# One kernel, two layers: first operands of three stages read one stage earlier, layer 1's constants queued behind x, the last statistics and stores reordered

## What was changed

Before the last stores of `norm_and_qkv`, SyncE reads the first q, k and v of attention. Before the last stores of `attention0`, it reads the first weights and the first x of layer 1. At the end of `linear_attention`, it reads the first two pairs of projection operands, into the front of the image buffer `rows_of_x`. These buffers and their semaphores now live across stages. In `linear_attention` the constants (mask, pointwise weights) and the first tap bands are issued after the x loads of samples 2, 3 and 4, no longer before that of sample 2; VectorE makes the pointwise blocks after sample 6; GpSimd's edge clearing waits for `inside` and no longer for these blocks. In `project_and_normalise` VectorE computes the last affine ahead of the last add of the first pass, ScalarE takes the last square root ahead of the last normalisation of that pass, and the second pass's stores go out by channel tile (512 KB) in place of by sample (1 MB).

```diff
                         sp.dma_start(dst, stage[u % STAGES][:]).then_inc(stored[u % STAGES], 16)
+                        if not nxt and u == 7:
+                            for i in range(STAGES):
+                                sp.wait_ge(stored[i], 16 * b * UNITS // STAGES)
+                            sp.dma_start(keep["q_pair"][:, 0:N], io["qk_scr"][0, 0]).then_inc(keep["q_in"], 16)
+                            sp.dma_start(keep["k_pair"][:, 0:N], io["qk_scr"][0, 4]).then_inc(keep["q_in"], 16)
+                            sp.dma_start(keep["v_in"][:], io["v_scr"][0]).then_inc(keep["v_read"], 16)
                 pairs(sp, body)
...
         identb = sb("identb", [P, P], BF16)
-        qf = sb("q_pair", [P, WIDE])
-        kf = sb("k_pair", [P, WIDE])
+        qf, kf, vf = keep["q_pair"], keep["k_pair"], keep["v_in"]
         qa = [sb(f"q_int{i}", [P, N], BF16) for i in range(4)]
         ka = [sb(f"k_int{i}", [P, N], BF16) for i in range(4)]
-        vf = sb("v_in", [P, NB, C])
         va = [sb(f"v_int{i}", [P, NB, HEADS0, VA], BF16) for i in range(2)]
...
-                load_pair(0, 0, 0)
-                load_v(0)
                 load_pair(0, 1, 1)
...
                 samples(sp, body)
+                for i in range(2):
+                    sp.wait_ge(out_st[i], 48 * (B - 1) * 4 + 48)
+                sp.dma_start(keep["w_qkv1"][:], io["w_qkv1"][:, 0:P].rearrange("(t p) o -> p t o", p=P)).then_inc(keep["first_in"], 16)
+                sp.dma_start(keep["x_pair"][0][:, 0], io["x1_high"][0]).then_inc(keep["first_in"], 16)
+                sp.dma_start(keep["x_pair"][0][:, 1], io["x1_low"][0]).then_inc(keep["first_in"], 16)
                 for m in range(8):
...
-                pool.wait_ge(blocks, 1)
+                pool.wait_ge(edges_ready, 1)
                 for c in range(TBUF):
...
-                load_w(0)
-                load_x1(0, 0)
-                sp.dma_start(ident[:], io["ident"]).then_inc(consts_in, 16)
-                sp.dma_start(mask[:], io["head_mask"]).then_inc(consts_in, 16)
+                sp.dma_start(ident[:], io["ident"]).then_inc(ident_in, 16)
                 load_x1(0, 1)
-                for q in range(8):
-                    h, l, g = q // 4, q // 2 % 2, q % 2
-                    dst = slice(32 * (2 * h + l) + 16 * g, 32 * (2 * h + l) + 16 * g + 16)
-                    src = slice(32 * (2 * g + l) + 16 * h, 32 * (2 * g + l) + 16 * h + 16)
-                    sp.dma_start(pwc[dst], io["w_pw"][src]).then_inc(consts_in, 16)
-                    sp.dma_start(turned_mask[dst], io["head_mask"][src, P:VK]).then_inc(consts_in, 16)
-
-                for c in range(TBUF):
-                    load_taps(c)
                 for u in range(UN):
...
                             load_x1(m // B, m % B)
+                        if u == 0 and b == 2:
+                            sp.dma_start(mask[:], io["head_mask"]).then_inc(consts_in, 16)
+                            for q in range(8):
+                                h, l, g = q // 4, q // 2 % 2, q % 2
+                                dst = slice(32 * (2 * h + l) + 16 * g, 32 * (2 * h + l) + 16 * g + 16)
+                                src = slice(32 * (2 * g + l) + 16 * h, 32 * (2 * g + l) + 16 * h + 16)
+                                sp.dma_start(pwc[dst], io["w_pw"][src]).then_inc(consts_in, 16)
+                                sp.dma_start(turned_mask[dst], io["head_mask"][src, P:VK]).then_inc(consts_in, 16)
+                            for c in range(TBUF):
+                                load_taps(c)
                         if u % 3 == V:
...
+                sp.wait_ge(x_ready, ring["conv", UN - 1, CHUNKS - 1] + 1)
+                n = back_no["back", 1, HT - 1, 0]
+                for i in (n - 1, n):
+                    sp.wait_ge(a_stored[i % 2], 32 * (i // 2 + 1))
+                ah_in, al_in = projection_rows(keep)
+                for i in range(2):
+                    part = slice(i * HALF, (i + 1) * HALF)
+                    sp.dma_start(ah_in[i], io["att_high"][0, :, :, part]).then_inc(keep["att_in%d" % i], 16)
+                    sp.dma_start(al_in[i], io["att_low"][0, :, :, part]).then_inc(keep["att_in%d" % i], 16)
+
             @block.tensor
...
                         pe.wait_ge(w_split, u + 1)
-                    pe.wait_ge(x1_in[m % 2], 32 * (m // 2 + 1))
+                    if m == 0:
+                        pe.wait_ge(keep["first_in"], 48)
+                    else:
+                        pe.wait_ge(x1_in[m % 2], 32 * ((m + 1) // 2))
                     for half in range(2):
...
                     if u == 0 and b == 0:
-                        pe.wait_ge(consts_in, 18 * 16)
+                        pe.wait_ge(ident_in, 16)
                     pe.wait_ge(act_evac, act_no["qkv", u, b] + 1)
...
                 def weights(u):
-                    act.wait_ge(w_in, 16 * (u + 1))
+                    if u == 0:
+                        act.wait_ge(keep["first_in"], 48)
+                    else:
+                        act.wait_ge(w_in, 16 * u)
                     nc.scalar.activation(w32[:], w32[:], ACT.Copy, scale=W_SCALE).then_inc(w_scaled, 1)
...
                     nc.vector.memset(inside[32 * g:32 * (g + 1), 0:2], float(1 - g % 2))
-                    nc.vector.memset(inside[32 * g:32 * (g + 1), 2:4], float(g % 2))
+                    last = nc.vector.memset(inside[32 * g:32 * (g + 1), 2:4], float(g % 2))
+                last.then_inc(edges_ready, 1)
                 weights(0)
-                dve.wait_ge(consts_in, 18 * 16)
-                for u in range(UN):
-                    last = nc.vector.tensor_tensor(
-                        pwb[:, u, :].rearrange("p (h d) -> p h d", d=D1),
-                        pwc[:, u, :].unsqueeze(1).broadcast_to([P, HPT, D1]),
-                        turned_mask.unsqueeze(2).broadcast_to([P, HPT, D1]), ALU.mult)
-                last.then_inc(blocks, 1)
+                def point_blocks():
+                    dve.wait_ge(consts_in, 17 * 16)
+                    for u in range(UN):
+                        last = nc.vector.tensor_tensor(
+                            pwb[:, u, :].rearrange("p (h d) -> p h d", d=D1),
+                            pwc[:, u, :].unsqueeze(1).broadcast_to([P, HPT, D1]),
+                            turned_mask.unsqueeze(2).broadcast_to([P, HPT, D1]), ALU.mult)
+                    last.then_inc(blocks, 1)
+
                 dve.wait_ge(cleared, 1)
...
                                     weights(u + 1)
+                                if u == 0 and b == 6:
+                                    point_blocks()
                             elif key[0] == "prod":
...
         w32, wh, wl = projection_weights(keep)
-        ah = [sb(f"att_high_in{i}", [P, KT, HALF], FP16) for i in range(2)]
-        al = [sb(f"att_low_in{i}", [P, KT, HALF], FP16) for i in range(2)]
+        ah, al = projection_rows(keep)
         ring = [sb(f"x1_in{i}", [P, CP, N])[:] for i in range(XT - 2)] + [t.rearrange("p (a t) o -> p a (t o)", a=2) for t in w32]
...
                     part = slice((i % 2) * HALF, (i % 2 + 1) * HALF)
-                    sp.dma_start(ah[k % 2][:], io["att_high"][i // 2, :, :, part]).then_inc(att_in[k % 2], 16)
-                    sp.dma_start(al[k % 2][:], io["att_low"][i // 2, :, :, part]).then_inc(att_in[k % 2], 16)
-
-                load_att(0)
-                load_att(1)
+                    sp.dma_start(ah[k % 2], io["att_high"][i // 2, :, :, part]).then_inc(att_in[k % 2], 16)
+                    sp.dma_start(al[k % 2], io["att_low"][i // 2, :, :, part]).then_inc(att_in[k % 2], 16)
+
                 sp.dma_start(gamma[:], io["bn_gamma"]).then_inc(consts_in, 16)
...
                                              ACT.Copy, scale=1.0 / W_SCALE).then_inc(y_made, 1)
-                    if p == 1 and i % 2 == 1:
+                    if p == 1 and i % 2 == 1 and i < ITEMS - 1:
                         normalise(0, i // 2)
                 deviation(1)
+                normalise(0, B - 1)
                 for b in range(B):
...
                     if i == ITEMS - 1:
+                        affine(p)
                         if p == 1:
                             add(0, B - 1)
-                        affine(p)
                     elif p == 1 and i % 2 == 1:
...
                 for b in range(B):
-                    store(1, b)
+                    for c in range(CP):
+                        pool.wait_ge(added, CP * (B + b) + c + 1)
+                        dst = io["out"][b].rearrange("(t p) n -> p t n", p=P)[:, CP + c, :]
+                        pool.dma_start(dst, y[1][:, b, c]).then_inc(stored[b % 2], 16)
                 for i in range(2):
-                    pool.wait_ge(stored[i], 16 * B)
+                    pool.wait_ge(stored[i], 16 * (B // 2 + CP * B // 2))
...
         keep["bn_part"] = sb("bn_part", [P, CT, 2 * B, 6])
```

(35 more changed lines are left out.)

## The computation

```python
x = randn(8, 512, 32, 32)
# layer 0
h = group_norm(x, gn_w, gn_b)
q, k, v = split(qkv_w @ h + qkv_b)            # 8 heads of 64
q, k, v = fake_quant(q), fake_quant(k), fake_quant(v)   # min and max of the whole tensor
a = softmax((q * s).T @ (k * s)) @ v
x = x + proj_w @ a + proj_b
# layer 1
qkv = w_qkv @ x                               # 64 heads of 8
qkv_ms = concat(qkv, pointwise(depthwise5x5(qkv)))
vk = [v, 1] @ relu(k).T ;  out = vk @ relu(q) ;  out = out[:-1] / (out[-1:] + 1e-15)
out = w_proj @ out
out = (out - mean(out)) * rsqrt(var(out) + 1e-5) * bn_gamma + bn_beta   # over batch and pixels
x = out + x
```

## Baseline

| what | value |
|---|---|
| median of three runs | 3827.09 us (3820.64 to 3830.72) |
| profiled execution, its own time | 3827.92 us |
| its span | 3825.8 us |
| TensorE matmul busy | 3422.8 us, 89% |
| VectorE busy | 2088.4 us, 55% |
| ScalarE busy | 1601.5 us, 42% |
| GpSimd busy | 1308.6 us, 34% |
| hardware DMA queue, moved | 537.44 MB |

### Its profile

How to read it: one execution, slowest core, us unless ns; L and a number is a source line. 1 busy time by engine, 2 the same in 40 slices (tenths; PEclk the granted TensorE clock), 3 DMA queues, 4 the chain that set the end, 5 groups by cost and what they waited for, 6 DMA issues and landing times. The chain is left out here.

```text
span 3825.8 us, 73036 instructions
## 1 busy us (share of the span) xinstructions
PE 3422.8 (89%) x29584; PEld 2056.7 (54%) x29584; DVE 2088.4 (55%) x2904; ACT 1601.5 (42%) x1585; POOL 1308.6 (34%) x1053
## 2 busy tenths in 40 slices
PE   6999967888888888889699999999999999969995
PEld 2444423444444444445367776776667676744442
DVE  5666658787877888788212544264326432551123
ACT  4232316766767767677222333233223322321123
POOL 4010117887878888789200011001100110010001
PEclk9999988999999999999899999999999999989998
DMA  5333231112123121221587667767766777626697
GB/s 196 134 144 126 99 139 51 56 46 106 57 88 108 46 105 52 89 90 45 177 272 281 249 229 247 269 261 237 263 231 262 246 262 243 223 90 213 211 326 276
DMA packets 233579, 654.63 MB, mean 171 GB/s; under 512 B 23028, under 2 KB 111732, under 8 KB 205608
## 3 DMA queue, kind: packets, MB, share of 16 engines
q1 hardware_dynamic: 203440, 537.44, 40.5%
q0 software_dynamic: 29456, 112.21, 7.7%
q10 hardware_dynamic: 360, 0.37, 0.0%
HBM read 479.69 MB, written 169.86 MB: 170 GB/s over the span
## 5 line engine op out<-in xcount | busy, mean ns | idle before, releaser
L587 POOL TENSOR_TENSOR exp_lo<-exp 128x1024 bf16<-128x1024 f32 x512 | 1017.5, 2016 | 212.0 <-ACT exp L843 210.9
L898 DVE TENSOR_REDUCE max_parts<-ps_s 128x1 f32<-128x512 f32 x1024 | 654.9, 682 | 197.5 <-PE ps_s L678 190.0
L843 ACT ACTIVATE exp<-ps_x,score_scale 128x1024 f32<-128x1024 f32 x512 | 559.2, 1109 | 130.3 <-PE ps_x L700 121.9
L1253 PE MATMUL ps_x<-x_pair,w_qkv_high 128*128 128x512 f16 x1536 | 461.9, 383 | 32.8 <-DMA x_pair<-x_low 29.8
L678 PE MATMUL ps_s<-k_int,q_int 128*128 128x512 bf16 x1024 | 358.7, 400 | 84.9 <-DVE max_parts L898 54.3
L1284 PE MATMUL ps_x<-rows_of_x,tap_band 64*64 64x256 f32 x7680 | 425.8, 379 | 0.9 <-issue 0.9
L1476 DVE STREAM_TRANSPOSE conv<-conv_of_x 128x1024 f32<-128x1024 f32 x96 | 185.0, 1928 | 397.6 <-ACT conv_of_x L1410 395.7
L700 PE MATMUL ps_x<-q_int,k_int 128*128 128x512 bf16 x1024 | 320.7, 396 | 80.3 <-ACT x_high_stage L818 40.6
L1464 DVE STREAM_TRANSPOSE rows_of_x<-qkv 128x1024 f32<-128x1024 f32 x96 | 190.3, 1982 | 359.4 <-ACT qkv L1368 245.7
L1284 PEld LDWEIGHTS ps_x<-rows_of_x,tap_band 64*64 64x64 f32 x7680 | 318.5, 132 | 104.8 <-issue 3.3
L716 PE MATMUL ps_o<-v_int,exp 128*128 128x65 bf16 x4096 | 328.5, 196 | 38.0 <-DVE o_t L929 33.0
(11 more groups left out here) (160 smaller groups left out, 5297.5 us busy)
## 6 DMA issues: line engine op xcount, KB each, us to landing
x_pair<-x_high SPq DMA_DIRECT2D x96, 1024.0 KB, 5.1
x_pair<-x_low SPq DMA_DIRECT2D x96, 1024.0 KB, 8.2
tap_band<-tap_table_scr SPq DMA_DIRECT2D x384, 170.0 KB, 3.4
qk_scr<-qkv_stage SPq DMA_DIRECT2D x64, 512.0 KB, 2.6
k_relu_t_scr<-k_relu_t POOLq DMA_DIRECT2D x64, 512.0 KB, 7.3
k_relu_t_back<-k_relu_t_scr SPq DMA_DIRECT2D x64, 512.0 KB, 7.8
att_high_in<-att_high_scr SPq DMA_DIRECT2D x32, 1024.0 KB, 6.0
att_low_in<-att_low_scr SPq DMA_DIRECT2D x32, 1024.0 KB, 8.3
```

What stands on the lines that cost most here:

```text
L587: nc.gpsimd.tensor_tensor(ex_lo[j][:], ex[j][:], ex[j][:].bitcast(BF16)[:, 1::2], ALU.subtract).then_inc(lo_made, 1)
L843: nc.scalar.activation(ex[j][:], flat(xslot(b, key, first)[:]), ACT.Exp, scale=keep["score_scale"][:]).then_inc(x_evac, 1)
L898: nc.vector.tensor_reduce(part[h % 2][:, u // 2, u % 2:u % 2 + 1], ps_s[u % 2][:], AX.X, ALU.max).then_inc(s_max, 1)
L1253: last = nc.tensor.matmul(slot(key)[:, half, :], wt[u % 2][:, t, :], xt[m % 2][:, t, half * HALF:(half + 1) * HALF], start=(t == 0 and i = ...
```

## Timing with the edit

Run time stayed within half a per cent, down by 0.18%.

| | kernel before | changed kernel |
|---|---|---|
| median, 20 runs each | 3823.68 us (3817.4 to 3835.0) | 3817.61 us (3807.74 to 3827.02) |
| ratio, with its 95% interval | | 0.9982 [0.9973, 0.999] |
| profiled execution, its span | 3827.92 us, 3825.8 us | 3817.63 us, 3815.5 us |

The change takes 6 us off, 0.18%. That is clear of zero and less than the 0.3% that the prediction counts as a gain.

A forecast was written before the change was run, and what follows sets the result against it. TensorE waits for first operands at each seam, is busy or paced by x loads inside stages, and DMA bounds the last 35 us. Terms 0 + 4 + 9 + 0 = 13 us, from 3827 to 3814 us, range 3805 to 3823.

The forecast's parts named there:

- This term, predicted at 9 us: Last stage's (projection's) start: operands already lie ready, so TensorE's wait goes; 9 us gained, nothing gives them back.
- Attention's start, predicted 0: Attention's start: early q and k reads gain nothing, since GpSimd's fill of q_int released ScalarE's first scaling; 0 us.
- Layer 1's start, predicted 4 us of gain: Layer 1: earlier start, shorter wait before sample 2, later taps holding TensorE before sample 5; of 13 us about 4 remain.
- The end, predicted 0 give or take 2: Kernel's end: last pass begins about 1 us sooner, first pass's last store leaves 2 us later, stores end with the queue.

## Looking back

### Why the prediction came close, and which steps missed

The prediction was 3814 us, a gain of 13 us made of 0 + 4 + 9 + 0, with 0.55 for faster by over 0.3%. Measured are 3817.61 us against 3823.68, a gain of 6 us, ratio 0.9982 [0.9973, 0.999]: the sign is right, the outcome held likeliest did not come, and two of the four terms were too good, by 4.2 and 2.9 us (the traces give 0 - 0.2 + 9.0 - 2.9 = 5.9 us). That the time is only 3.6 us off is in part luck: the kernel before, 3827.09 us as the median of three runs, has a median of 3823.68 us in 20 runs. Taken from there, a gain of 13 us would be 3810.7 us, 6.9 us from the measured time.

**Main cause of the measured gain.** The first operands of the last stage are in place when it starts. TensorE's first product comes 0.2 us after the stage's start in place of 9.2 us, and nothing beyond scatter gives these 9.0 us back. With that read alone put back at the stage's start, the kernel took 3827.7 us, ratio to the kernel before 1.0016 [1.0006, 1.0025], and TensorE started 9.1 us after the stage again; so without it the change would lose time. This term, predicted at 9 us, was right.

**Attention's start, predicted 0: right.** The q and k reads now stand one stage earlier, and ScalarE's first scaling still comes 8.2 us after GpSimd's first long fill, released by GpSimd's last fill of `q_int`. When the scaling and the first integers waited only for the fills that they need, TensorE's first score came 5.3 us sooner, and the kernel took 3806.95 us, ratio 0.9957 [0.9943, 0.9971]. The early reads were worth nothing alone, because a longer wait stood beside theirs. They are not all of those 5.3 us either. In the kernel before, the read of k was issued 0.9 us after the first fill and landed 4.4 to 4.7 us later, so by an estimate from these times the scaling could start 5.3 to 5.6 us after the fill with the fills split alone, against 8.2 us before and 2.0 us with both. No run has the split fills without the early reads, so this share is not shown.

**Layer 1's start, predicted 4 us of gain: missed in size.** The mechanism was as foretold. The first product starts 2.0 us after the stage in place of 8.3, the wait before sample 2 (counted from 0) shrinks from 9.76 to 1.37 us, and a stand of 17.56 us before sample 5 takes it back. TensorE waits there for ScalarE, ScalarE for the landing of a k store, and GpSimd issues that store only once it has cleared the third tap band. The prediction had TensorE resume 50 us after the stage's start; it resumed after 54.5 us (1878.46 to 1932.99), and the kernel before started that sample after 55.3 us. Of the 4.5 us too many, 2 are the tap bands (the third one cleared after 44.9 us, predicted about 43). The rest is the k store behind them, with 8.3 us from its issue at 1923.61 to ScalarE's start at 1931.91; the x loads of samples 5 and 6, issued from 1916.79 on, were under way at the same time, and the DMA engines were busy throughout the stand (345 GB/s). The 0.7 us that were left went in half clock after the stand. These are rows of windows in the changed kernel: start and end, length, busy time of PE, PEld, DVE, ACT and POOL with their counts, granted clock, DMA share, GB/s.

```profile
1933.00:1936.30 3.30, 3.30 (x8) 1.15 (x9) 2.42 (x2) 2.65 (x4) 0.53 (x1) 0.50 0.83 336
1936.30:1939.80 3.50, 3.50 (x18) 1.62 (x17) 0.06 (x1) 0.38 (x1) 0.53 (x1) 1.00 0.37 150
```

After the stand the granted clock is 0.50, the 1.2 GHz level, for 3.3 us with 8 matmuls; in the 3.5 us behind them it is 1.00, the 2.4 GHz level, with 16 more (the row counts 18, with two at its edges). Sample 5 took 7.0 us, in the kernel before 5.4 us. From the stage's start to the first convolution it is 80.9 us against 80.7: no gain. The Trainium skill, "TensorE: Matmul & The Clock Gate", section "Wait — 56ns, not 53.3ns?", gives 426.7 ns between starts of matmuls with 512 columns on the cold array and 215.7 ns on the warm one; this trace agrees, with 0.427 us (1934.25 to 1935.53 for three matmuls) and 0.216 us (1936.98 to 1938.92 for nine).

What the runs showed in place of one stand is a chain of waits, one behind the other. With GpSimd's clearing behind the first k stores the stand was gone, and waits of 3.9 and 10.3 us for x came up; the convolution started after 77.7 us. With the constants ahead of x again, it was 11.94 us before sample 2 and 78.0 us in all. The same layer-1 code as the changed kernel's gave 80.9, 77.7, 81.0 and 81.0 us in four executions, so 3 us are not to be told apart here. 1.7 us of that difference is the clock: in the execution with 77.7 us sample 7 ran at a granted clock of 1.00 and took 6.5 us to its last transposes, in the other three 8.2 us at a mean of 0.79. Only the 29 small reads taken out of SyncE's list, and issued by GpSimd and ScalarE at the stage's start, brought it to 74.8 us, with the kernel at 3811.73 us, ratio 0.9966 [0.9955, 0.9976]. The cost of constants and taps was moved from sample 2 to sample 5 by the change; it is SyncE's issue time (from 1901.74 to 1916.74 in the changed kernel) and the DMA engines' own time.

**The end, predicted 0 give or take 2: missed, it is 2.9 us slower.** The prediction saw both parts, that the last pass starts about 1 us sooner and that the last first-pass store leaves 2 us later, and let them cancel. They don't, as the end hangs on the queue alone: 11.54 MB have to move after TensorE's last result, at about 410 to 430 GB/s once the queue is full. In GpSimd's list the second-pass stores stand behind a read that waits for the last first-pass store to land. In the changed kernel that read went out at 3785.04, and nine second-pass stores followed without a wait: their additions were done early and gained nothing. A queue that begins 2.2 us later (6.7 us after the last result, against 4.5) ends later. With only the order put back, and the split stores kept, the stretch took 40.3 us in place of 42.8 (39.9 before the change), though its last store left 1.4 us later. The kernel's time with that order, 3813.75 us, ratio 0.9976 [0.9966, 0.9986], is too near for the times alone to tell.

**What stays open.** How much of the 3 us between 78 and 81 us in layer 1's start belongs to the order of the reads, and how much to scatter. The four stretches between the places where the change moves a wait (up to attention's start, attention, layer 1 from its first convolution, the last stage from its first product to its last result) differ by -1.9, -1.4, -3.0 and +1.9 us between the two traces; over the other runs with the same code there they vary by 1.6, 3.7, 6.1 and 3.3 us, and no cause is claimed for them. With the last stage's read put back the kernel lost 13 us by the middles of the intervals (6 to 20 us by their ends), where its trace shows 9; the difference is not explained.

### What to carry to other kernels

Before reading an operand early, look which wait ends last at that place, and which ends next to last: the gain is the distance between them, 9 us where nothing stood behind the read, 0 where fills of another engine did. Reads moved behind others in a queue keep their cost; they hit whoever needs them next, here GpSimd, whose tap clearing stood ahead of the k stores. Where a stage ends in a full DMA queue, start the queue sooner; here the last store left 1.4 us sooner and the end came 2.5 us later.

### What was not expected of the hardware

GpSimd's fills of 128x1024 bf16 took 0.95 us each in the changed kernel; where attention's scaling was released sooner and ScalarE and VectorE worked beside them, two of the eight fills of the q and k buffers took 1.50 us. In the window of tap reads (1912.0 to 1918.5 us in the changed kernel) the DMA engines were busy for 0.97 of the time and moved 215 GB/s, where the transfers of the end move 410 to 430.
